# The second tile of x asked for directly behind the first, with new instruction orders on all engines

## The chip, the cores and the metric

The kernel runs on the 8 cores of one Trainium2 chip, each core on its own 512 of 4096 tokens, with no traffic between the cores. The metric is the time of one execution in microseconds of the slowest core.

Each core has five engines that run instruction streams of their own and meet only at semaphores: TensorE (PE, with its weight loads PEld), VectorE (DVE), ScalarE (ACT), GpSimd (POOL) and SyncE (SP). In this kernel SP issues every data transfer.

## The reference, cut to what matters

```python
x = x + attention(layernorm(x), W_qkv, W_out, b_out)
x = x + moe(layernorm(x), gate_w, W1, W2, W3, Ws1, Ws2, Ws3)

# attention, for every token by itself (heads against heads, 16 heads of 16):
qkv = (x @ W_qkv).reshape(b, s, 3, 16, 16)
w = softmax(einsum('bshd,bsHd->bshH', q, k) / 4)
out = einsum('bshH,bsHd->bshd', w, v).reshape(b, s, 256) @ W_out + b_out

# moe: 16 experts of 176 rows, top 2 of 4 groups, top 4 experts, and a shared one of 352 rows
combine = gate(x)                          # sigmoid, group and expert choice, weights
g = silu(x @ W1.T) * (x @ W3.T) * combine  # all 16 experts are computed for all tokens
y = g @ W2.T
z = silu(x @ Ws1.T) * (x @ Ws3.T) @ Ws2.T
```

x is (4, 1024, 256) in float32, and so are the weights. Attention mixes only the heads of one token, so tokens are independent.

## The kernel before, in words

A core's 512 tokens are 4 tiles of 128 (t = 0 to 3). Tiles 0 and 1 go through attention first, then the expert stage of the pair 0/1 begins, and attention of tiles 2 and 3 is woven into it; then comes the expert stage of the pair 2/3.

Attention of tile t, in the names of the code. `statistics`, `moments`, `centred` and `variance` (VectorE, norm 0) make the centred tile `xn` and the variance. `inverse_deviation` (GpSimd) makes the row factor `rstd`. `n1_transposed` (TensorE) and `n1_out` (ScalarE) put the transposed tile into `nt`. `qk(t, 0)`, `qk(t, 1)` and `values(t)` are the products for q, k and v, and `qk_out`, `values_out` (ScalarE) bring them out, scaled by `rstd`. `qk_transposed` and `v_transposed` (VectorE) rearrange them. Then follow `dots(t)`, `maximum`, `shift`, `score_transposed`, `softmax_exp`, `v_grouped`, `values_grouped`, `attended`, `divided`, `att_transposed`, `at_out` and `projection`. The second layernorm (norm 1) ends with `normalised`, `n2_transposed`, `n2_hi` and `n2_lo`.

The expert stage is made of 26 units, 4 of them shared and 22 routed. In unit k TensorE does `up(k, 0)` and `up(k, 1)`; `silu(k)` (ScalarE), `scaled(k)` (GpSimd), `gated(k)` (VectorE), `g_split(k)` (ScalarE) and `g_rest(k)` (VectorE) follow, and then `down(k)`. Every expert weight is used as a high and a low part: `split_piece(k)` on ScalarE makes the high part of piece k (36 pieces in all) and `split_piece(k)` on GpSimd the low part. A piece must have landed for that.

The order of the work on each engine is a list of calls written out by hand, one list for each engine. An engine takes its calls strictly in that order, and each call waits for the semaphores that it needs. So the order of a list also sets who waits behind whom:

- SP asks for x of tile 0, the q weights `load(0)`, the k weights `load(1)`, x of tile 1, the v weights `load(2)`, the bias, W_out `load(3)`, pieces, x of tiles 2 and 3, and the other pieces. From the seventh load on, load n waits until load n-6 has landed.
- VectorE begins with `statistics(0, 0)` and `statistics(0, 1)`, and only behind these come `moments(0, 0)`, `moments(0, 1)`, `centred(0)`. `statistics(0, 1)` waits for x of tile 1.
- GpSimd has `inverse_deviation(0, 0)`, `split_piece(0)`, and then `inverse_deviation(0, 1)`; `split_piece(0)` waits for ScalarE's `split_piece(0)`.
- TensorE begins with four `filler` products whose result is never used, and has three single `filler(1)` later: one before `attended(0, 0)`, one before `n2_transposed(0)` and one before `up(0, 0)`.

```python
def statistics(norm, t):
    if norm == 0:
        dve.wait_ge(x_in[min(t, 2)], 16)
...
def qk(t, s):
...
    if t == 0:
        wait_load(pe, s)
```

Lines of the profile: 216 the loads of weights, 218 and 221 x of tiles 0 and 1, 244 ScalarE's and 489 GpSimd's `split_piece`, 250 `n1_out`, 259 `qk_out`, 304 `x1_out`, 495 `inverse_deviation`, 624 `statistics`, 641 `centred`, 675 `maximum`, 997 shared `up`, 1013 the products with `w_att` (q, k, v, W_out), 1022 `n1_transposed` and `n2_transposed`, 1042 `filler`, 1074 `dots`, 1086 `v_grouped`, 1098 `attended`, 1108 `att_transposed`, 1118 the residual in `projection`, 1159 routed `up`, 1187 and 1203 `down`.

Of the kernel before, what the change touches and what calls it, by code (L numbers as in the profile page):

```python
# [78 lines left out]
def build(nc, x, weights, b_out, out):  # L79
    with ExitStack() as ctx:  # L80
# [126 lines left out]
        def _(sp):  # L207
# [30 lines left out]
        def _(act):  # L238
# [128 lines left out]
            at_out(0)  # L367
            values_grouped(1)
            split_piece(11)
            softmax_exp(1, 0)  # L370
            x1_out(0)
            split_piece(12)
            softmax_exp(1, 1)
            n2_hi(0)
            split_piece(13)
            split_piece(14)
# [3 lines left out]
            split_piece(15)  # L380
            x1_out(1)
            split_piece(16)
            g_split(0)
            n2_hi(1)
            split_piece(17)
            n1_out(2)
            spread_out(0)
            silu(1)
            router_exp(1)
            split_piece(18)  # L390
            g_split(1)
            qk_out(2, 0)
            split_piece(19)
            n1_out(3)
            silu(2)
            split_piece(20)
            qk_out(2, 1)
            values_out(2)
            spread_out(1)
            g_split(2)  # L400
            split_piece(21)
            silu(3)
            split_piece(22)
            values_grouped(2)
            g_split(3)
            silu(4)
            split_piece(23)
            qk_out(3, 0)
            split_piece(24)
            softmax_exp(2, 0)  # L410
            split_piece(25)
# [4 lines left out]
            g_split(5)  # L416
            split_piece(26)
            qk_out(3, 1)
            g_split(6)
            values_out(3)  # L420
            split_piece(27)
            silu(7)
            split_piece(28)
            at_out(2)
            x1_out(2)
            split_piece(29)
            g_split(7)
            silu(8)
            split_piece(30)
            silu(9)  # L430
            g_split(8)
            split_piece(31)
            split_piece(32)
            split_piece(33)
            g_split(9)
            n2_hi(2)
            silu(10)
            softmax_exp(3, 0)
            values_grouped(3)
            g_split(10)  # L440
            split_piece(34)
            softmax_exp(3, 1)
            silu(11)
            g_split(11)
            silu(12)
            split_piece(35)
# [10 lines left out]
            g_split(14)  # L457
            silu(15)
            spread_out(3)
            silu(16)  # L460
            g_split(15)
# [9 lines left out]
            silu(21)  # L471
            silu(22)
            g_split(21)
# [3 lines left out]
            silu(24)  # L477
            silu(25)
            g_split(24)
# [3 lines left out]
        def _(pool):  # L483
# [56 lines left out]
            split_piece(12)  # L540
            scaled(2)
            split_piece(13)
            split_piece(14)
            scaled(3)
            add_bias(2)
            split_piece(15)
            scaled(4)
            add_bias(3)
# [5 lines left out]
            scaled(6)  # L554
            split_piece(20)
            split_piece(21)
            split_piece(22)
            scaled(7)
            split_piece(23)
            split_piece(24)  # L560
            split_piece(25)
            scaled(8)
            split_piece(26)
# [3 lines left out]
            inverse_deviation(1, 2)  # L567
            split_piece(29)
            split_piece(30)
            scaled(10)  # L570
            split_piece(31)
            split_piece(32)
            split_piece(33)
            split_piece(34)
            scaled(11)
# [16 lines left out]
        def _(dve):  # L592
# [256 lines left out]
            gated(0)  # L849
            routing(0, 8)  # L850
            routing(0, 9)
            normalised(1)
            g_rest(0)
            n2_lo(1)
            routing(0, 10)
# [544 lines left out]
```

## Time and profile before

| | us |
|---|---|
| median of 3 runs | 171.33 (171.2 to 173.63) |
| the profiled execution's own time | 171.32 |
| its span, slowest core (core 2) | 169.5 |
| the spans of its 8 cores | 167.6 to 169.5 |
| mean granted TensorE clock, share of full speed | 0.99 on core 3, 0.98 on the other seven |
| TensorE busy | 154.2 (91% of the span) |

The span runs from a core's first to its last instruction; 1.8 us of the execution's own time lie outside it. In the rows below times are in us from the start of the span, "idle before" is the time for which the engine stood before that instruction, and behind "<-" stands what ended it. PE is TensorE, PEld its weight loads.

### The profile page before, as it was taken

The page shows a single profiled execution, that of the slowest core. Times are in us where ns is not written, and L with a number is a line of the kernel's source. Part 1 is how long each engine was busy: PE and PEld are TensorE (multiplying, and loading weights), DVE is VectorE, ACT ScalarE, POOL GpSimd, SP SyncE. Part 2 cuts the span into 40 slices and gives each one's busy share as a digit, 9 for nine tenths or more (in the row PEclk, how much of TensorE's full clock was granted, in tenths as well). Part 3 has the DMA queues.
Part 4 walks back from the last instruction along what each step waited for, and adds up shares of the span by engine and source line. Part 5 has one row for each costly group of instructions (what it writes and reads, how often), then busy time and mean ns, then how long its engine had stood idle before and what let it go on. Part 6 is the DMA issues. An engine that isn't in the chain of part 4 may idle for free.

```text
span 169.5 us, 3600 instructions; the slowest of 8 cores (167.6 to 169.5 us)
## 1 busy us (share of the span) xinstructions
PE 154.2 (91%) x1412; PEld 142.2 (84%) x1412; DVE 89.4 (53%) x224; ACT 82.2 (48%) x152; POOL 84.2 (50%) x82
## 2 busy tenths in 40 slices
PE   6289878787999999999999999989999999999983
PEld 5066667476999999999999999959989999999972
DVE  5216986686386855347357526686334242342342
ACT  3025896467675659364526954644123232322320
POOL 5010991117984969589898984200333333323320
PEclk9999985899999999999999999999999999999999
DMA  6899999999200000000000000001000000000001
GB/s 114 204 301 310 280 281 297 248 277 273 104 4 0 4 0 0 4 2 0 0 4 0 6 0 0 4 0 62 0 6 0 0 0 4 0 0 4 0 0 62
DMA packets 6898, 12.10 MB, mean 71 GB/s; under 512 B 737, under 2 KB 1762, under 8 KB 6882
## 3 DMA queue, kind: packets, MB, share of 16 engines
q1 hardware_dynamic: 6882, 11.88, 24.7%
q8 instruction: 11, 0.18, 0.5%
q14 instruction: 5, 0.04, 0.1%
HBM read 11.36 MB, written 0.52 MB: 70 GB/s over the span
## 4 chain that ended last, share of the span: by engine, by line
PE 77%; DVE 6%; ACT 6%; DMA 3%; issue 3%; POOL 2%; SPq 1%; DVEq 0%; ACTq 0%; POOLq 0%
PE hb L1159 35%; PE y L1203 9%; PE scores L1203 9%; PE scores L1013 6%; DMA xs<-x 3%; PE hb L997 3%; PE ops L1013 3%; PE scores L1074 2%; PE ops L1022 2%; PE ops L1108 2%; PE y L1187 1%; PE ops L1098 1%; ACT w_hi L244 1%; POOL w_lo L489 1%; PE ops L1118 1%
## 5 line engine op out<-in xcount | busy, mean ns | idle before, releaser
L1159 PE MATMUL hb<-xt,w_hi 128*128 128x256 f32 x352 | 57.3, 285 | 0.0
L507 POOL TENSOR_TENSOR g<-g,spread 128x512 f32<-128x512 f32 x22 | 28.4, 1289 | 49.5 <-ACT g L330 35.5
L489 POOL TENSOR_TENSOR w_lo<-loaded,w_hi 128x512 fp32r<-128x512 f32 (+3 forms) x36 | 46.8, 1325 | 7.3 <-ACT w_hi L244 7.3
L1159 PEld LDWEIGHTS hb<-xt,w_hi 128*128 128x128 f32 x352 | 48.0, 189 | 0.2
L1159 PE MATMUL hb<-xt,w_lo 128*128 128x256 f32 x176 | 35.1, 280 | 0.0
L340 ACT ACTIVATE g_hi<-hb 128x512 fp32r<-128x512 f32 (+1 forms) x26 | 15.1, 580 | 32.4 <-DVE hb L773 17.1
L779 DVE TENSOR_TENSOR g_lo<-hb,g_hi 128x512 fp32r<-128x512 f32 (+1 forms) x26 | 17.4, 669 | 24.0 <-ACT g_hi L340 23.8
L1159 PEld LDWEIGHTS hb<-xt,w_lo 128*128 128x128 f32 x176 | 27.1, 189 | 0.0
L773 DVE TENSOR_TENSOR hb<-hb,g 128x512 f32<-128x512 f32 x22 | 15.3, 696 | 20.1 <-POOL g L507 10.5
L330 ACT ACTIVATE g<-hb 128x512 f32<-128x512 f32 (+1 forms) x26 | 15.0, 577 | 22.0 <-PE hb L1159 14.7
L244 ACT ACTIVATE w_hi<-loaded 128x512 fp32r<-128x512 f32 (+3 forms) x36 | 21.9, 641 | 0.0
L495 POOL TENSOR_TENSOR rstd<-var,neg_half 128x1 f32<-128x1 f32 x8 | 4.5, 561 | 20.2 <-DVE var L635 20.2
L1203 PE MATMUL scores<-w_hi,g_hi 128*128 128x256 f32 x44 | 11.0, 284 | 1.0 <-ACT g_hi L340 1.0
L662 DVE STREAM_TRANSPOSE work<-work 128x512 f32<-128x512 f32 x8 | 8.5, 1058 | 6.5 <-ACT work L259 6.5
L1203 PE MATMUL y<-w_hi,g_hi 128*128 128x256 f32 x44 | 11.7, 300 | 0.0
L1013 PE MATMUL scores<-w_att,nt 128*128 128x256 f32 x36 | 11.1, 444 | 0.5 <-ACT nt L250 0.5
L1203 PE MATMUL y<-w_lo,g_hi 128*128 128x256 f32 x44 | 10.8, 281 | 0.0
L1203 PE MATMUL scores<-w_lo,g_hi 128*128 128x256 f32 x44 | 10.8, 280 | 0.0
L1203 PEld LDWEIGHTS scores<-w_hi,g_hi 128*128 128x128 f32 x44 | 8.3, 188 | 1.4 <-ACT g_hi L340 1.4
L1013 PEld LDWEIGHTS scores<-w_att,nt 128*128 128x128 f32 x36 | 7.6, 229 | 1.8 <-ACT nt L250 0.9
L1203 PEld LDWEIGHTS y<-w_hi,g_hi 128*128 128x128 f32 x44 | 8.3, 189 | 0.3
L1203 PEld LDWEIGHTS y<-w_lo,g_hi 128*128 128x128 f32 x44 | 8.3, 188 | 0.1
(134 smaller groups left out, 236.0 us busy)
## 6 DMA issues: line engine op xcount, KB each, us to landing
loaded<-weights SPq DMA_DIRECT2D x33, 256.0 KB, 5.8
w_att<-weights SPq DMA_DIRECT2D x4, 256.0 KB, 5.7
loaded<-weights SPq DMA_DIRECT2D x1, 384.0 KB, 8.6
loaded<-weights SPq DMA_DIRECT2D x1, 368.0 KB, 7.1
loaded<-weights SPq DMA_DIRECT2D x1, 352.0 KB, 7.7
xs<-x SPq DMA_DIRECT2D x2, 128.0 KB, 4.1
xs<-x SPq DMA_DIRECT2D x1, 256.0 KB, 9.1
out<-xs SPq DMA_DIRECT2D x1, 256.0 KB, 2.2
```

The lines of the kernel that those rows point to most:

```text
L244: copy(w_hi[:, piece_cols(k)], loaded[k][:], ACT.Copy).then_inc(piece_hi, 1)
L330: copy(g[:, :n], bank_of(k, 0)[:, :n], ACT.Silu).then_inc(silu_done, 1)
L340: copy(g_hi[:, :n], bank_of(k, part)[:, :n], ACT.Copy).then_inc(ghi_done, 1)
L489: tt(w_lo[:, piece_cols(k)], loaded[k][:], w_hi[:, piece_cols(k)].bitcast(F32), ALU.subtract).then_inc(piece_lo_p, 1)
L507: tt(g[:], g[:], spread[UNITS[k][1]][:].rearrange("p q t -> p (q t)"), ALU.mult).then_inc(scaled_done, 1)
L662: vec.transpose(qkvt_of[t % 2][:, s].rearrange("p t h -> p h t"), qkv[:, s]).then_inc(qkt_done, 1)
L773: vec.tensor_tensor(h3[:], h3[:], g[:], ALU.mult).then_inc(g_done, 1)
L779: vec.tensor_tensor(g_lo[:, :n], bank_of(k, part)[:, :n], g_hi[:, :n].bitcast(F32), ALU.subtract).then_inc(glo_done, 1)
L997: last = mm(to, left(lp, k), right(rp, k), start=start and k == 0, stop=stop and k == KD - 1, skip_group_check=True)
L1013: last = mm(to, left[:, k * P:(k + 1) * P], w_att[:, n * ATT + k * D:n * ATT + (k + 1) * D], start=k == 0, stop=stop and k == KD - 1, skip ...
L1159: last = mm(bank[:, q * PT:(q + 1) * PT], w[:, first:first + P], xt[p][:, part, k2, :], start=w is w_hi and part == 0 and k2 == 0, stop=w ...
L1203: return mm(y_at[2 * p + t], gp[:, q * PT + t * P:q * PT + (t + 1) * P], wp[:, at + q * D:at + (q + 1) * D], start=False, stop=stop, skip_ ...
```

## The change

SP asks for x of tile 1 directly behind x of tile 0, ahead of the q and k weights. No instruction is added to VectorE, ScalarE, GpSimd or SP and none is taken away; TensorE has two of its `filler(1)` less. All five lists of calls are reordered. The parts of the diff that the prediction speaks of:

```diff
@@ SP
             sp.dma_start(xs[0], x_v[0]).then_inc(x_in[0], 16)
+            sp.dma_start(xs[1], x_v[1]).then_inc(x_in[1], 16)
             load(0)
             load(1)
-            sp.dma_start(xs[1], x_v[1]).then_inc(x_in[1], 16)
             load(2)
@@ ScalarE
             values_out(0)
+            bias_out()
             n1_out(1)
-            bias_out()
             split_piece(0)
+            qk_out(1, 0)
+            softmax_exp(0, 0)
             split_piece(1)
-            split_piece(2)
-            split_piece(3)
-            qk_out(1, 0)
-            split_piece(4)
-            split_piece(5)
-            softmax_exp(0, 0)
             qk_out(1, 1)
             values_grouped(0)
             softmax_exp(0, 1)
             values_out(1)
+            split_piece(2)
+            split_piece(3)
+            split_piece(4)
+            split_piece(5)
+            at_out(0)
             split_piece(6)
             split_piece(7)
             split_piece(8)
+            softmax_exp(1, 0)
+            values_grouped(1)
+            x1_out(0)
+            softmax_exp(1, 1)
+            n2_hi(0)
...
@@ GpSimd
             inverse_deviation(0, 0)
+            inverse_deviation(0, 1)
+            add_bias(0)
             split_piece(0)
-            inverse_deviation(0, 1)
             split_piece(1)
+            add_bias(1)
             split_piece(2)
-            add_bias(0)
+            inverse_deviation(1, 0)
             split_piece(3)
             split_piece(4)
-            add_bias(1)
-            inverse_deviation(1, 0)
-            inverse_deviation(0, 2)
-            inverse_deviation(0, 3)
-            inverse_deviation(1, 1)
             split_piece(5)
             split_piece(6)
             split_piece(7)
+            inverse_deviation(1, 1)
             split_piece(8)
             split_piece(9)
+            inverse_deviation(0, 2)
...
@@ VectorE
             statistics(0, 0)
+            moments(0, 0)
             statistics(0, 1)
-            moments(0, 0)
+            centred(0)
             moments(0, 1)
-            centred(0)
+            variance(0, 0)
             centred(1)
-            variance(0, 0)
-            variance(0, 1)
             qk_transposed(0, 0)
             qk_transposed(0, 1)
+            variance(0, 1)
             v_transposed(0)
-            statistics(0, 2)
             maximum(0)
             shift(0, 0)
             score_transposed(0, 0)
+            shift(0, 1)
             qk_transposed(1, 0)
-            shift(0, 1)
             score_transposed(0, 1)
...
@@ TensorE
             qk(0, 1)
-            n1_transposed(1)
             values(0)
             bias_spread()
             dots(0)
+            n1_transposed(1)
             qk(1, 0)
             qk(1, 1)
             v_grouped(0)
             values(1)
-            filler(1)
             attended(0, 0)
             attended(0, 1)
             dots(1)
             att_transposed(0)
+            filler(1)
+            projection(0)
             v_grouped(1)
-            projection(0)
             attended(1, 0)
-            filler(1)
             n2_transposed(0)
             attended(1, 1)
-            filler(1)
             up(0, 0)
...
             up(1, 1)
+            qk(2, 0)
+            qk(2, 1)
+            g_transposed(1)
             up(2, 0)
-            qk(2, 0)
-            g_transposed(1)
+            values(2)
+            down(1)
+            up(2, 1)
...
             up(22, 1)
             down(21)
             up(23, 0)
+            up(23, 1)
             down(22)
-            up(23, 1)
             up(24, 0)
+            down(23)
             up(24, 1)
             up(25, 0)
-            down(23)
             up(25, 1)
             down(24)
             down(25)
```

VectorE's `finish_first()`, which adds the result of the pair 0/1, also moves: from before `g_rest(13)` to behind `gated(17)`.

## Rows read from the trace of the kernel before

**Rows 1.** The page: TensorE's busy time, its clock in 40 slices, and GpSimd's low parts.
```profile
PE 154.2 (91%) x1412; PEld 142.2 (84%) x1412; DVE 89.4 (53%) x224; ACT 82.2 (48%) x152; POOL 84.2 (50%) x82
...
PEclk9999985899999999999999999999999999999999
...
L489 POOL TENSOR_TENSOR w_lo<-loaded,w_hi 128x512 fp32r<-128x512 f32 (+3 forms) x36 | 46.8, 1325 | 7.3 <-ACT w_hi L244 7.3
```

**Rows 2.** Stretches, core 2: length, busy (count) of PE, PEld, DVE, ACT, POOL; clock, DMA.
```profile
25.00:35.00 10.00, 8.17 (x69) 5.99 (x62) 6.72 (x15) 5.93 (x13) 1.80 (x3) 0.70 0.99 276
...
45.00:110.00 65.00, 64.83 (x664) 62.66 (x663) 38.20 (x86) 40.69 (x73) 50.56 (x43) 1.00 0.01 2
110.00:124.30 14.30, 13.05 (x97) 11.62 (x95) 8.01 (x40) 5.74 (x11) 1.74 (x2) 1.00 0.06 19
```

**Rows 3.** The chain that ended last, core 2: start, length, what.
```profile
2.11 5.38 DMA xs<-x
...
18.41 0.56 POOL rstd L495
```

**Rows 4.** SP's queue in order of time, core 2: start, length, what.
```profile
0.74 0.38 SPq L218 DMA_DIRECT2D xs<-x  x1
1.18 0.89 SPq L216 DMA_DIRECT2D w_att<-weights  x2
```

**Rows 5.** Transfers issued at 0.7 and 1.2, at 1.6, at 2.1 and 2.6: last number, us to landing.
```profile
w_att<-weights SPq DMA_DIRECT2D x1, 256.0 KB, 3.7
xs<-x SPq DMA_DIRECT2D x1, 128.0 KB, 2.7
...
w_att<-weights SPq DMA_DIRECT2D x1, 256.0 KB, 5.4
...
w_att<-weights SPq DMA_DIRECT2D x1, 256.0 KB, 6.0
xs<-x SPq DMA_DIRECT2D x1, 128.0 KB, 5.4
```

**Rows 6.** TensorE in order of time, core 2: start, length, line, what, count.
```profile
1.57 3.78 PE L1042 MATMUL pa<-ident 128*128 128x256 f32 x8 [1.57 <-POOL ident L512]
8.46 0.69 PE L1022 MATMUL ops<-ident,xn 128*128 128x128 f32 x2 [3.12 <-DVE xn L641]
9.63 3.78 PE L1013 MATMUL scores<-w_att,nt 128*128 128x256 f32 x8 [0.47 <-ACT nt L250]
...
13.63 1.18 PE L1013 MATMUL scores<-w_att,nt 128*128 128x256 f32 x4
...
15.51 1.46 PE L1074 MATMUL scores<-work 32*64 32x64 f32 x64
...
25.70 1.22 PE L1108 MATMUL ops<-perm,att 128*128 128x128 f32 x4 [0.35 <-DVE att L703]
...
33.34 0.44 PE L1022 MATMUL ops<-ident,xm 128*128 128x128 f32 x2 [1.23 <-DVE xm L647]
```

**Rows 7.** The same 128x256 products with w_att at 9.6 and at 16.9: count, busy, mean.
```profile
L1013 PE MATMUL scores<-w_att,nt 128*128 128x256 f32 x8 | 3.8, 654 | 0.5 <-ACT nt L250 0.5
...
L1013 PE MATMUL hb<-w_att,nt 128*128 128x256 f32 x8 | 2.0, 392 | 0.0
```

**Rows 8.** VectorE in order of time, core 2.
```profile
17.04 1.22 DVE L675 TENSOR_REDUCE top<-scores 128x16 f32<-128x1024 f32 x1 [0.36 <-PE scores L1074]
...
25.22 0.42 DVE L703 TENSOR_TENSOR att<-xm,ops 128x256 f32<-128x256 f32 x1
```

**Rows 9.** Span of core 3, and its TensorE in order of time.
```profile
core 3: 167.6 us, clock 0.990
...
24.57 0.71 PE L1108 MATMUL ops<-perm,att 128*128 128x128 f32 x4 [0.80 <-DVE att L703]
...
27.75 0.59 PE L1013 MATMUL ops<-w_att,at 128*128 128x256 f32 x2 [1.30 <-issue]
...
31.38 0.44 PE L1022 MATMUL ops<-ident,xm 128*128 128x128 f32 x2 [1.36 <-DVE xm L647]
```

More of the change, by code:

```diff
@@ L379, in _ @@
             silu(0)
-            split_piece(15)
             x1_out(1)
-            split_piece(16)
+            split_piece(11)
             g_split(0)
             n2_hi(1)
+            n1_out(2)
+            split_piece(12)
+            silu(1)
+            spread_out(0)
+            router_exp(1)
+            split_piece(13)
+            qk_out(2, 0)
+            split_piece(14)
+            g_split(1)
+            split_piece(15)
+            silu(2)
+            split_piece(16)
+            values_out(2)
+            qk_out(2, 1)
+            spread_out(1)
+            g_split(2)
             split_piece(17)
[L386 to L389, printed above, removed]
+            silu(3)
             split_piece(18)
-            g_split(1)
-            qk_out(2, 0)
             split_piece(19)
             n1_out(3)
-            silu(2)
+            silu(4)
+            g_split(3)
             split_piece(20)
[L397 to L400, printed above, removed]
             split_piece(21)
-            silu(3)
             split_piece(22)
+            softmax_exp(2, 0)
+            split_piece(23)
             values_grouped(2)
[L405 to L411, printed above, removed]
             g_split(4)
@@ L540, in _ @@
             split_piece(12)
+            add_bias(2)
+            split_piece(13)
             scaled(2)
[L542 removed]
             split_piece(14)
             scaled(3)
[L545 removed]
+            inverse_deviation(0, 3)
+            scaled(4)
             split_piece(15)
[L547 to L548 removed]
             split_piece(16)
@@ L561, in _ @@
             split_piece(25)
+            scaled(7)
+            split_piece(26)
             scaled(8)
-            split_piece(26)
+            inverse_deviation(1, 2)
             split_piece(27)
@@ L566, in _ @@
             scaled(9)
-            inverse_deviation(1, 2)
             split_piece(29)
+            scaled(10)
             split_piece(30)
-            scaled(10)
             split_piece(31)
@@ L832, in _ @@
             divided(1, 2)
+            statistics(0, 3)
             routing(0, 0)
             routing(0, 1)
-            moments(0, 3)
             routing(0, 2)
@@ L838, in _ @@
             routing(0, 4)
-            variance(0, 2)
-            variance(0, 3)
+            moments(0, 2)
             routing(0, 5)
             centred(2)
-            routing(0, 6)
-            centred(3)
             statistics(1, 1)
-            routing(0, 7)
             moments(1, 1)
@@ L849, in _ @@
             gated(0)
+            routing(0, 6)
+            routing(0, 7)
+            normalised(1)
             routing(0, 8)
             routing(0, 9)
-            normalised(1)
             g_rest(0)
             n2_lo(1)
+            variance(0, 2)
             routing(0, 10)
+            moments(0, 3)
             routing(0, 11)
             routing(0, 12)
+            variance(0, 3)
             routing(0, 13)
@@ L862, in _ @@
             routing(1, 2)
+            qk_transposed(2, 0)
             routing(1, 3)
@@ L925, in _ @@
             statistics(1, 3)
+            moments(1, 3)
             routing(2, 0)
@@ L928, in _ @@
             routing(2, 2)
-            moments(1, 3)
+            variance(1, 3)
             routing(2, 3)
-            variance(1, 3)
             routing(2, 4)
@@ L1270, in _ @@
             up(4, 1)
+            v_grouped(2)
+            down(3)
             qk(3, 0)
-            down(3)
+            qk(3, 1)
             up(5, 0)
-            qk(3, 1)
+            attended(2, 0)
+            down(4)
             up(5, 1)
-            attended(2, 0)
             attended(2, 1)
-            down(4)
             up(6, 0)
@@ L1281, in _ @@
             down(5)
+            up(7, 0)
+            up(7, 1)
             values(3)
-            up(7, 0)
             att_transposed(2)
-            up(7, 1)
-            projection(2)
             down(6)
             up(8, 0)
+            projection(2)
+            dots(3)
+            down(7)
             up(8, 1)
-            dots(3)
             up(9, 0)
-            down(7)
             up(9, 1)
-            down(8)
             n2_transposed(2)
             up(10, 0)
+            v_grouped(3)
+            down(8)
             up(10, 1)
-            v_grouped(3)
             down(9)
             up(11, 0)
-            down(10)
+            up(11, 1)
             attended(3, 0)
             attended(3, 1)
-            up(11, 1)
+            down(10)
             up(12, 0)
+            att_transposed(3)
             up(12, 1)
-            att_transposed(3)
             up(13, 0)
```

131 lines of the change are left out of this document (59 added, 72 removed).

## The prediction

> **What bounds the kernel now.** I read the page first. TensorE is busy 154.2 of 169.5 us [rows 1], so the question is where its 15 us of idle time lie and where its busy time runs slow. The stretches answer the first: from 45 to 110 us it is busy 64.83 of 65, and from 110 to 124.3 it stands 1.25 us [rows 2]. So almost all idle time lies ahead of 45 us, and behind that point the kernel is a fixed amount of TensorE work. Whatever the start gives should move the end one for one. Two cores of the same execution bear this out: core 3 reaches `n2_transposed(0)` at 31.38, core 2 at 33.34 [rows 6, 9], 1.96 us apart, and their spans, 167.6 and 169.5, are 1.9 us apart.
>
> The chain of waits tells what the start waits for. Its longest link is the transfer of tile 1's x, 2.11 to 7.49 [rows 3]. Tile 0 does not need that x. It had landed itself at 0.74 + 2.7 = 3.4 [rows 4, 5]. But VectorE takes `statistics(0, 1)` ahead of `moments(0, 0)` and `centred(0)`, so tile 0 stands until tile 1 has landed. TensorE's fillers end at 1.57 + 3.78 = 5.35 and `n1_transposed(0)` starts only at 8.46 [rows 6]. That idle time has a second price. The eight products at 9.63 take 3.78 us, a mean of 654 ns, and the same eight at 16.9 take 2.0 us, 392 ns each [rows 7], so the first ones ran at the lower of the clock's two levels (1.2 instead of 2.4 GHz). The granted clock on the page reads 9 there [rows 1]; its record evidently begins later, and I go by the durations. Four products at 13.63 take 1.18 [rows 6]; there the clock had risen.
>
> **The transfers.** q weights landed at 1.18 + 3.7 = 4.9, k at 1.6 + 5.4 = 7.0, tile 1 at 2.1 + 5.4 = 7.5 and v at 2.6 + 6.0 = 8.6 [rows 4, 5]. In the new order tile 1 is issued at 1.12 (the end of the first issue). It can't land before 1.12 + 2.7 = 3.8. It should not land after 4.9, when twice the bytes, issued at that place, had landed. I take 4.2, nearer to the lower end because it carries half the bytes. The q weights then come behind 128 KB more. Between 4.9 and 7.0 the queue delivered 256 KB, so they land at about 5.9. The k weights land when the same three transfers had landed before, at 7.5, and v stays at 8.6. All other transfers keep their places; the seventh load waits for the q weights and so goes out 1 us later, with over 1 MB still queued ahead of it, which hides it.
>
> The DMA engines are full (share 0.99, 276 GB/s from 25 to 35 us [rows 2]), so what one transfer gains another loses. The Trainium skill says the same ("DMA: Bandwidth & Descriptors", section "Issuing engines are not separate DMA queues": all transfers run on the same 16 engines and interleave). By that rule tile 1's gain is the q weights' loss, 0.3 us by the page's 436 GB/s as an estimate and 1.0 us by the rows; the sum would be the same by either, because the q weights aren't wanted before 6.5.
>
> **Step 1: up to `dots(0)`.** VectorE has `moments(0, 0)` done before tile 1 lands, then `statistics(0, 1)` and `centred(0)`. Before, landing to first transpose took 8.46 - 7.49 = 0.97 us with moments included; from 4.2 that gives 5.2 at the latest, so the fillers' end at 5.35 binds and `n1_transposed(0)` starts 3.1 us earlier. Tile 1 may land as late as 4.4 for free; later than that costs one for one. q follows 1.17 later as before (9.63 - 8.46), at 6.5, and its weights (5.9) are there with 0.6 us to spare. Each product is 1.9 us at the low clock and 1.0 at the high one. TensorE's work now runs from 1.57 with only a 0.5 us gap, where before 3.1 us lay idle between fillers and transpose, so I let the clock rise during q or k. With an early rise the weights bind: k at 7.5 to 8.5, v from 8.6. With none v starts at 6.5 + 3.8 = 10.3. Before it started at 13.63, and `dots(0)` at 15.51. `n1_transposed(1)` no longer stands ahead of v (0.2 us). So `dots(0)` gains 5.0 with an early rise; if all three run slow it gains 13.63 - 10.3 = 3.3 less the 0.7 by which a slow v product (1.9) exceeds the 1.18 of before, that is 2.6. I take 4.4: k starts at the low clock, v at the high.
>
> **Step 2: `dots(0)` to `att_transposed(0)`.** VectorE works through this without rest: `maximum(0)` starts at 17.04 and `att` is written at 25.22 + 0.42 = 25.64 [rows 8], 8.6 us. The same eleven instructions stand there in the new order. Before, GpSimd held tile 1's `rstd` behind its first low part, until 18.41 + 0.56 = 18.97 [rows 3], and `qk_out(1, 0)` waited for it. That wait goes, as `inverse_deviation(0, 1)` is ahead of the split, but VectorE's own row of work is late next, so I credit nothing. `n1_transposed(1)` now comes behind `dots(0)`: transpose 0.4, `n1_out` 0.5, product 1.0, `qk_out` 0.5, together 2.4 us, against some 3.3 us of VectorE's `maximum`, two shifts and a transposition ahead of `qk_transposed(1, 0)`. So it is covered by 0.9 us; at the low clock by nothing. `values_out(1)` sits behind two group copies and an exponential on ScalarE, and I count 0.3 us of waiting for it (0 to 0.5).
>
> **Step 3: `att_transposed(0)` to `n2_transposed(0)`.** It took 33.34 - 25.70 = 7.6 us on core 2 [rows 6], with the clock down (0.70 in the mean from 25 to 35 [rows 2]) and `v_grouped(1)` ahead of the projection. On core 3, whose clock stayed up, it took 31.38 - 24.57 = 6.8, in which the projection stood 1.30 us for nothing that the profile shows [rows 9]; 5.5 without. In the new order the projection comes first, behind one filler that fills the wait for `at_out`. I get transposes 0.7, copy and filler 0.6, projection with residual 1.5, statistics to `rstd` 1.7, the rest of ScalarE's row and `normalised` 1.1: 5.6 at the high clock, and about 1.8 more if the TensorE parts run slow. The gain is 2.0 or 0.2. Seven of eight cores have the lower mean clock, so I take 0.9.
>
> **Step 4: to the expert stage and the end.** The two fillers taken out (0.7 us each) lay beside VectorE's and ScalarE's work; their end decided nothing except up to 0.3 us before `up(0, 0)`. GpSimd now does the low parts of pieces 3 to 7 (5 x 1.3 = 6.6 us [rows 1]) between the `inverse_deviation` of the second norm for tile 0 and that for tile 1, where it used to stand idle. If tile 1's variance is ready within that time, it waits for the piece in hand and those behind it: 0 to 1.3 us for one. From 45 us on nothing is added, so all that is gained arrives at the end. The reorderings there only swap products that TensorE does anyway. In its tail `down(23)` now comes before `up(24, 1)`, which leaves one product less to cover the last `silu`-`scaled`-`gated` chain, while `g_split(24)` comes sooner; I work out about 0.6 us of idle time where 0.75 was. All this is 0, with 0.6 to either side.
>
> **Sum.** 4.4 - 0.3 + 0.9 + 0 = 5.0 us. The profiled execution took 171.32 (1.8 outside its span), the median is 171.33, so 166.3 us.
>
> **The rivals.**
> *Fast clock.* The clock rises in the q product and does not fall later: 5.0 + 2.0 - 0.3 - 0.4 for waits on other engines = 6.3, 165.0 us. For it speaks core 3 of before. Against it: it must hold on all eight cores.
> *Part of it.* k and v run slow, or tile 1 lands at 4.9 and more, and the clock falls again: 2.6 + 0.2 + 0.2 = 3.0, 168.3 us. For it: x of tile 0, issued first, needed until 3.4, and tile 1 is behind it.
> *No gain.* The stage from 33 to 45 us, where attention of tile 1, the gate of tile 0 and the first expert products alternate, has another order on all engines, and a wait there could take it all back: 171 us. Against it: the new order puts q and k of tile 2 (1.7 us), which wait for nothing late, ahead of `up(2, 0)`.
> *Slower, by the clock.* Without the filler ahead of `attended(0, 0)` TensorE has only short, narrow products between `values(1)` and `att_transposed(0)`, some 4 us. In the stretch from 25 to 35 us the granted clock was 0.70 behind such a quiet spell [rows 2]. If it falls there and stays down through the first expert products, the next 20 us, which hold some 16 us of TensorE work by the 8.17 in 10 there, need 16 more, of which half lies beside other waits: +8 against -5.0, 174.3 us. It decides from about 10 us of low clock on. For it: the two fillers less. Against it: before, one fall cost core 2 only some 2 us against core 3, and the expert products are dense. The Trainium skill has the rule behind this rival ("TensorE: Matmul & The Clock Gate", section "HAM oscillation — how this bites in real kernels": idle gaps throttle TensorE again and the next work starts cold). By that rule the removed filler is a loss and the closed gap at 5.35 a gain; the trace shows both effects, with 0.70 and with 654 against 392 ns.
>
> **How the numbers follow.** Forecast 166.3 with its own spread of 165.5 to 167.4: 0.50. Fast clock 165.0: 0.18. Part 168.3: 0.17. No gain: 0.09. Slower: 0.06. The range takes in the fast case and the middle of the partial one, 164.5 to 168.5. Two per cent, about what a measurement of this kernel tells from no change, is 3.4 us, the point 167.9. Faster by more than that are the forecast, the fast case and under half of the partial one: 0.75. Within it the rest of the partial one and most of no gain: 0.18. Slower 0.07.
>
> **What would show it.** The first `n1_transposed` on TensorE at 5.4 instead of 8.46, x of tile 1 landed by 4.4, `dots(0)` near 11.1, `att_transposed(0)` near 21.6, `n2_transposed(0)` near 28.3, all in the slowest core, and then 5 us all the way to the last product. The steps are wrong if q starts after 7, if any weights are what `qk` or `values` wait for by over 0.5 us, if the clock is still low at `dots(0)`, or if TensorE stands for over 2 us between 28 and 42.

## The result, and the profile after

The changed kernel takes 167.09 us (median of all 4 runs), the kernel before 171.31: a ratio of 0.970, with a 95% interval of 0.961 to 0.980. The forecast was 166.3. In some executions the cores of one die run at a lower clock and the time is several per cent longer; these, and a run more than 1.5% above the fastest of its kernel, are left out of the ratios and of the single times below, which leaves 166.27, 166.56 and 167.61 for the changed kernel. The profiled execution took 166.27, of which 1.8 us lie outside the span of 164.5, as before. Its spans are 164.5 on core 7, 164.0 on core 1 and 162.6 to 162.8 on the other six.

TensorE is busy 3.1 us less than in [rows 1], and on core 7 the granted clock reads full in every slice. From the page of the changed kernel:

```profile
PE 151.1 (92%) x1408; PEld 139.5 (85%) x1408; DVE 89.4 (54%) x224; ACT 82.6 (50%) x152; POOL 84.4 (51%) x82
PEclk9999999999999999999999999999999999999999
```

The windows of core 7 answer to [rows 2]. TensorE's clock from 25 to 35 us was 0.70 and is 1.00; GpSimd is busy 7.02 us there instead of 1.80, the low parts that now stand early. From 45 to 110 us TensorE is as full as before (64.64 of 65 us).

```profile
25.00:35.00 10.00, 7.40 (x64) 5.66 (x62) 7.64 (x28) 7.43 (x16) 7.02 (x7) 1.00 0.99 285
45.00:110.00 65.00, 64.64 (x658) 61.49 (x657) 38.12 (x88) 40.08 (x75) 43.87 (x37) 1.00 0.01 2
```

The chain of waits answers to [rows 3]. The transfer of tile 1 is gone from it, and another has taken its place, that of the q weights. Slowest core (start, us, what):

```profile
1.17 0.42 SPq L219
1.59 0.05 issue
1.64 5.49 DMA w_att<-weights
7.13 0.14 issue
7.27 3.77 PE scores L1013 x8
```

TensorE on the slowest core, where [rows 6] are the same instructions before: the first transpose starts at 5.64 instead of 8.46, `dots(0)` (L1074) at 12.74 instead of 15.51, `att_transposed(0)` (L1108) at 22.99 instead of 25.70, `n2_transposed(0)` (L1022 from `xm`) at 28.34 instead of 33.34. q, k and v are one group of twelve, as no transpose stands between them now. Further lines of the code in the rows from here on: 269 `values_out`, 280 `values_grouped`, 285 `softmax_exp`, 299 `at_out`, 647 `normalised`, 662 `qk_transposed`, 670 `v_transposed`, 703 the last part of `divided`.

```profile
5.64 0.69 PE L1022 MATMUL ops<-ident,xn 128*128 128x128 f32 x2 [0.30 <-DVE xn L641]
7.27 4.77 PE L1013 MATMUL scores<-w_att,nt 128*128 128x256 f32 x12 [0.94 <-DMA w_att<-weights]
...
12.74 1.46 PE L1074 MATMUL scores<-work 32*64 32x64 f32 x64
...
19.55 1.25 PE L1098 MATMUL ops<-work,vg 128*64 128x64 f32 x32 [1.20 <-ACT vg L280]
20.73 1.48 PE L1074 MATMUL hb<-work 32*64 32x64 f32 x64
22.99 0.71 PE L1108 MATMUL ops<-perm,att 128*128 128x128 f32 x4 [0.79 <-DVE att L703]
23.54 0.60 PE L1042 MATMUL pa<-ident 128*128 128x256 f32 x2
24.18 1.13 PE L1013 MATMUL ops<-w_att,at 128*128 128x256 f32 x4
...
28.34 0.44 PE L1022 MATMUL ops<-ident,xm 128*128 128x128 f32 x2 [0.46 <-DVE xm L647]
```

Core 0 of the same execution shows what is special about core 7. The same twelve matmuls take 3.06 us there and 4.77 here, and `dots(0)` comes at 10.54:

```profile
6.78 3.06 PE L1013 MATMUL scores<-w_att,nt 128*128 128x256 f32 x12 [0.47 <-ACT nt L250]
...
10.54 1.47 PE L1074 MATMUL scores<-work 32*64 32x64 f32 x64
```

On the six cores with spans up to 162.8 the twelve take 3.1 to 3.7 us; on cores 1 and 7 they take 4.82 and 4.77, and those two cores end last. Before, eight of these matmuls took 3.78 us at 1.2 GHz and four 1.0 at 2.4 GHz [rows 7], together 4.8: so q and k ran at 1.2 GHz on cores 1 and 7 and v at 2.4. ScalarE's copies of q, k and v on core 7 agree: k's follows q's by 1.7 us, v's follows k's by 1.0.

```profile
9.41 0.47 ACT L259 ACTIVATE work<-scores,rstd 128x256 f32<-128x256 f32 x1 [2.66 <-PE scores L1013]
11.11 0.47 ACT L259 ACTIVATE work<-scores,rstd 128x256 f32<-128x256 f32 x1 [1.23 <-PE scores L1013]
12.12 0.47 ACT L269 ACTIVATE work<-scores,rstd 128x256 f32<-128x256 f32 x1 [0.54 <-PE scores L1013]
```

VectorE's part of step 2 on core 7, to compare with [rows 8]: `maximum(0)` starts at 14.27, and `att` is written at 22.52 + 0.42 = 22.94, 8.7 us later.

```profile
14.27 1.23 DVE L675 TENSOR_REDUCE top<-scores 128x16 f32<-128x1024 f32 x1 [0.59 <-PE scores L1074]
...
22.52 0.42 DVE L703 TENSOR_TENSOR att<-xm,ops 128x256 f32<-128x256 f32 x1
```

The start of `n2_transposed(0)`, 28.34 on core 7 and 26.12 to 27.83 on the others, again sets the end. From it to the end of the span are 136.2 us on core 7, 136.0 on core 0, and before 136.2 on cores 2 and 3 [rows 6, 9].

| step, slowest core | before | after | gain | predicted |
|---|---|---|---|---|
| 1: start to `dots(0)` | 15.51 | 12.74 | 2.8 | 4.4 |
| 2: to `att_transposed(0)` | 10.19 | 10.25 | -0.1 | -0.3 |
| 3: to `n2_transposed(0)` | 7.64 | 5.35 | 2.3 | 0.9 |
| 4: to the end of the span | 136.2 | 136.2 | 0 | 0 |
| sum | 169.5 | 164.5 | 5.0 | 5.0 |

The sum came as forecast, but of its terms one was 1.6 too high and another 1.4 too low; that the two cancel is luck. The experiments say which part of the change each belongs to.

### The profile page after: what moved, and what is told of

It reads as the page before. It is cut to its first block, busy times and chain, and to the rows that moved or that the text cites. A ratio compares the mean times of both kernels' runs of the same rounds, so it can differ in the third digit from the quotient of the medians.

```text
span 164.5 us, 3592 instructions; the slowest of 8 cores (162.6 to 164.5 us)
## 1 busy us (share of the span) xinstructions
PE 151.1 (92%) x1408; PEld 139.5 (85%) x1408; DVE 89.4 (54%) x224; ACT 82.6 (50%) x152; POOL 84.4 (51%) x82
## 4 chain that ended last, share of the span: by engine, by line
PE 80%; DVE 7%; ACT 3%; DMA 3%; issue 2%; POOL 1%; SPq 0%; DVEq 0%; ACTq 0%
PE hb L1159 38%; PE y L1203 10%; PE scores L1203 9%; PE scores L1013 5%; DMA w_att<-weights 3%; PE hb L997 3%; PE scores L1074 3%; PE ops L1013 2%; PE ops L1108 1%; PE scores L1187 1%; PE y L1187 1%; PE ops L1098 1%; DVE work L681 1%; PE ops L1022 1%; POOL w_lo L489 1%
## 5 line engine op out<-in xcount | busy, mean ns | idle before, releaser
L340 ACT ACTIVATE g_hi<-hb 128x512 fp32r<-128x512 f32 (+1 forms) x26 | 15.1, 582 | 35.7 <-DVE hb L773 19.3
L244 ACT ACTIVATE w_hi<-loaded 128x512 fp32r<-128x512 f32 (+3 forms) x36 | 21.9, 642 | 0.0
L1013 PE MATMUL scores<-w_att,nt 128*128 128x256 f32 x36 | 10.6, 444 | 0.9 <-DMA w_att<-weights 0.9
```

The source lines that it names most:

```text
L244: copy(w_hi[:, piece_cols(k)], loaded[k][:], ACT.Copy).then_inc(piece_hi, 1)
L340: copy(g_hi[:, :n], bank_of(k, part)[:, :n], ACT.Copy).then_inc(ghi_done, 1)
L1013: last = mm(to, left[:, k * P:(k + 1) * P], w_att[:, n * ATT + k * D:n * ATT + (k + 1) * D], start=k == 0, stop=stop and k == KD - 1, skip ...
```

## The experiments

Each ratio is to the kernel before, run on the same chip.

### e1: the transfer alone

The kernel before, with one edit:

```diff
             sp.dma_start(xs[0], x_v[0]).then_inc(x_in[0], 16)
+            sp.dma_start(xs[1], x_v[1]).then_inc(x_in[1], 16)
             load(0)
             load(1)
-            sp.dma_start(xs[1], x_v[1]).then_inc(x_in[1], 16)
```

> The kernel before with the one transfer moved and every list of calls as before. Theory (the transfer opens the start, the lists let the gain through): the first n1_transposed starts at 5.4 to 6, but ScalarE has its first four high parts ahead of qk_out(1, 0), and the fourth piece lands only near 15, so attention stops again behind them: att_transposed(0) at 23 to 24.5 instead of 25.70, in all 168 to 169. Rival (the transfer is all of it): 166 to 167, as the changed kernel. Rival (without the lists it is worth nothing): 171.

Measured: 169.50 to 170.16 us, ratio 0.990 (0.986 to 0.994), a gain of 1.6 us; the 168 to 169 expected was too low, though attention does stop again. `dots(0)` came 5 us earlier, at 10.47 on the slowest core, and `att_transposed(0)` only 0.7, at 24.99. Step 2 took 14.5 us instead of 10.2. VectorE shows the first of the waits in it: `statistics(0, 2)`, which the old list has ahead of `maximum(0)` (L675), waits for the next tiles' x.

```profile
10.36 1.05 DVE L670 STREAM_TRANSPOSE work<-work 128x512 f32<-128x512 f32 x1
14.81 0.43 DVE L624 BATCH_NORM_STATS2 stats<-xs 128x6 f32<-128x256 f32 x1 [3.39 <-DMA xs<-x]
15.15 1.21 DVE L675 TENSOR_REDUCE top<-scores 128x16 f32<-128x1024 f32 x1
```

ScalarE shows the second. Six high parts (L244) stand ahead of `softmax_exp(0, 0)` (L285), and three of them wait 0.90 to 1.50 us for their piece to land; the exponential's input was there at 17.83, and it starts at 18.96.

```profile
13.31 0.84 ACT L244 ACTIVATE w_hi<-loaded 128x768 fp32r<-128x768 f32 x1 [0.90 <-DMA loaded<-weights]
15.41 0.63 ACT L244 ACTIVATE w_hi<-loaded 128x512 fp32r<-128x512 f32 x1 [1.25 <-DMA loaded<-weights]
...
18.42 0.63 ACT L244 ACTIVATE w_hi<-loaded 128x512 fp32r<-128x512 f32 x1 [1.50 <-DMA loaded<-weights]
18.96 0.61 ACT L285 ACTIVATE work<-work 128x512 f32<-128x512 f32 x1
```

TensorE then stands 5.21 us, and what follows runs slow: `att_transposed(0)` takes 1.22 us for what takes 0.71 at the high clock, the projection 1.91 for 1.13.

```profile
20.80 1.97 PE L1098 MATMUL ops<-work,vg 128*64 128x64 f32 x32 [5.21 <-ACT vg L280]
22.71 2.35 PE L1074 MATMUL hb<-work 32*64 32x64 f32 x64
24.99 1.22 PE L1108 MATMUL ops<-perm,att 128*128 128x128 f32 x4
...
26.86 1.91 PE L1013 MATMUL ops<-w_att,at 128*128 128x256 f32 x4
```

In the kernel before, `maximum(0)` started at 17.04 [rows 8], long after that x had landed (at 14.6 there), and none of the six high parts waited for its piece. The waits were there in its lists and cost nothing, because tile 0 was later than they.

### e2: the lists alone

The changed kernel, with SP's order of before:

```diff
             sp.dma_start(xs[0], x_v[0]).then_inc(x_in[0], 16)
-            sp.dma_start(xs[1], x_v[1]).then_inc(x_in[1], 16)
             load(0)
             load(1)
+            sp.dma_start(xs[1], x_v[1]).then_inc(x_in[1], 16)
```

> The changed kernel's lists of calls with x of tile 1 behind the q and k weights as before. Theory: n1_transposed(0) waits for x of tile 1 until about 8.3, dots(0) stays near 15, and only the part between att_transposed(0) and n2_transposed(0) gains some 2 us: 168.5 to 170. Rival (the lists alone do it): 166 to 167. Rival (the lists are worth nothing without the transfer): 171 to 172.

Measured: 169.54, 169.93 and 170.85 us, ratio 0.992 (0.986 to 0.998), a gain of 1.3 us. Core 7, one of the two slowest:

```profile
8.45 0.69 PE L1022 MATMUL ops<-ident,xn 128*128 128x128 f32 x2 [3.10 <-DVE xn L641]
9.61 5.15 PE L1013 MATMUL scores<-w_att,nt 128*128 128x256 f32 x12 [0.47 <-ACT nt L250]
...
15.46 1.46 PE L1074 MATMUL scores<-work 32*64 32x64 f32 x64
...
26.29 0.71 PE L1108 MATMUL ops<-perm,att 128*128 128x128 f32 x4 [0.78 <-DVE att L703]
...
31.63 0.44 PE L1022 MATMUL ops<-ident,xm 128*128 128x128 f32 x2 [0.46 <-DVE xm L647]
```

Here `n1_transposed(0)` waits for tile 1 as before and step 1 gives nothing (15.46). Step 3, at 31.63 - 26.29 = 5.34 us, is the 5.35 of the changed kernel: that gain is the lists' alone. The transfer alone gives 1.6 us and the lists alone 1.3; both together give 4.7, and 5.4 on the chip on which e1 and e2 ran (e4). The rest comes only when both are there.

### e3, e12: tile 0 ahead of tile 1 on VectorE, the transfer where it was

The changed kernel with SP's order of before, as in e2, and on VectorE:

```diff
             statistics(0, 0)
             moments(0, 0)
-            statistics(0, 1)
             centred(0)
-            moments(0, 1)
             variance(0, 0)
+            statistics(0, 1)
+            moments(0, 1)
             centred(1)
```

> As the lists-only kernel, but VectorE takes moments(0, 0), centred(0) and variance(0, 0) ahead of statistics(0, 1), so tile 0 needs no x of tile 1, and the q and k weights keep their places ahead of it. Theory (the stop was VectorE's order; the transfer is only one way round it, and it pays with later q weights): q starts near 6.3 with its weights there at 4.9 to 5.5, the 0.9 us wait for them in the changed kernel is gone, 165.5 to 166.5, same as or up to 1 us better than the changed kernel. Rival (tile 1's x is needed early for its own sake): over 167.5.

Measured: 164.68, 164.86 and 165.72 us, ratio 0.963 (0.957 to 0.968), 6 us faster than before without moving any transfer, and better than the 165.5 to 166.5 expected. Core 7, the earliest of the eight:

```profile
4.94 0.38 PE L1022 MATMUL ops<-ident,xn 128*128 128x128 f32 x2
5.80 3.09 PE L1013 MATMUL scores<-w_att,nt 128*128 128x256 f32 x12 [0.47 <-ACT nt L250]
...
9.74 1.47 PE L1074 MATMUL scores<-work 32*64 32x64 f32 x64 [0.23 <-DVE work L662]
...
19.98 0.71 PE L1108 MATMUL ops<-perm,att 128*128 128x128 f32 x4 [0.78 <-DVE att L703]
```

The transpose comes directly behind the fillers, the q weights, ahead in the queue again, are there in time, and all eight cores do the twelve matmuls in 2.9 to 3.7 us. So it was tile 0's place behind tile 1 in VectorE's list that held the start back; an early tile 1 takes that wait away too, and makes a smaller one for the q weights. Two cores still came late to 163.9: their clock reads 0.50 from 28 to 32 us, and from `n2_transposed(0)` to the end they take 138.3 us instead of 136.1 to 136.5.

e12 is the same kernel again.

> The tile-0-first kernel again, as the comparison for the one with the filler: 164.7 to 165.7, and below the changed kernel's 165.5 to 167.6.

Measured: 164.48, 164.83 and 166.10 us, ratio 0.967 (0.962 to 0.972), all spans 161.6 to 162.7 in the profile.

### e4: the changed kernel again

> The changed kernel again, to compare the others with on the same chip. 166.2 to 167.6; the slowest core should again be one in which q, k and v all run at the low clock.

Measured: 165.47 and 166.2 us, ratio 0.967 (0.961 to 0.973), one of the two below the range expected. Cores 1, 3, 5 and 7 had spans of 163.9 to 164.4, and on these the twelve matmuls took 4.7 to 4.9 us; the others, with 162.2 to 162.9, had 3.1 to 3.3. So the late cores are again those whose q and k ran at the low clock (v did not, as on core 7 above), with other cores on the late side than in the first profile. The six runs of e3 and e12 have a mean of 165.1 us and the five of the changed kernel 166.4; the intervals overlap, so tile 0 first is the best version found, but its lead is likely and not shown.

### e5: statistics(0, 2) later, on top of e1

```diff
             v_transposed(0)
-            statistics(0, 2)
             maximum(0)
...
             normalised(0)
+            statistics(0, 2)
             statistics(0, 3)
...
             routing(0, 1)
+            moments(0, 2)
             moments(0, 3)
```

`moments(0, 2)`, which needs these statistics, moves with them from ahead of `score_transposed(1, 1)`.

> The swap-only kernel with one thing more: VectorE's statistics(0, 2), which in it stood 3.39 us ahead of maximum(0) for x of tile 2, comes behind normalised(0). Theory (ScalarE's high parts are the next stop, and they end attention's wait by themselves): maximum(0) starts at about 12 instead of 15.15, yet softmax_exp(0, 0) stays behind the sixth piece at 18 to 19 and att_transposed(0) at 23.5 to 25; 169 to 169.7, no more than 0.5 us gained. Rival (VectorE's wait for tile 2 was what ate the gain): 166.5 to 167.5.

Measured: 169.3 to 170.7 us, ratio 0.991 (0.988 to 0.994), against 0.990 of e1. `att_transposed(0)` comes at 22.8 to 24.5 instead of 23.6 to 25.0, and next to nothing of it reaches the end, as expected: removing VectorE's wait alone is not enough. The opposite case, with ScalarE's high parts moved and `statistics(0, 2)` left, was not run.

### e6: ScalarE's and GpSimd's places too

On top of e5: on ScalarE `split_piece(1)` behind `softmax_exp(0, 0)` and `split_piece(2)` to `(5)` behind `values_out(1)`, as in the changed kernel; on GpSimd `inverse_deviation(0, 1)` ahead of `split_piece(0)`.

> The kernel before this one, and also ScalarE's pieces 1 to 5 where the changed kernel has them (only piece 0 ahead of qk_out(1, 0), only piece 1 ahead of qk_out(1, 1)), and GpSimd's inverse_deviation(0, 1) ahead of its first low part. Theory (these few moves are what lets the early start through to att_transposed(0)): att_transposed(0) at 21 to 23 as in the changed kernel, the projection still behind v_grouped(1), so 167 to 168.3. Rival (a new order on TensorE is needed too): 169 or more.

Measured: ratio 0.991 (0.986 to 0.995), seven runs of 169.9 to 170.4 us and two of 168.4 and 168.5. Step 2 is repaired, with 20.70 - 10.46 = 10.2 us on core 0; whether the moves on ScalarE or the one on GpSimd did it is not shown, as they were made together. The time missed the expectation. The spans say why:

```profile
core 3: 164.7 us, clock 0.990
core 4: 164.1 us, clock 1.000
core 5: 168.6 us, clock 0.958
core 6: 168.2 us, clock 0.957
```

On ScalarE nine high parts now stand in a row ahead of `at_out(0)`, and the projection waits for that; on core 0:

```profile
20.70 0.71 PE L1108 MATMUL ops<-perm,att 128*128 128x128 f32 x4 [0.78 <-DVE att L703]
...
23.48 1.13 PE L1013 MATMUL ops<-w_att,at 128*128 128x256 f32 x4 [1.63 <-ACT at L299]
```

Cores 0 and 4 stay at the high clock all through that and end first. On cores 1, 2, 5 and 6, whose spans are 168.1 to 168.6, it had fallen already: `dots(1)` takes 1.8 to 2.2 us there and 1.47 on the other four. It fell behind the wait of `attended(0, 0)` for the group copy, which all eight cores have alike (1.68 or 1.69 us). Core 5 in windows of 4 us (busy us of PE, PEld, DVE, ACT, POOL, then the clock, DMA share and GB/s):

```profile
20.00:24.00 4.00, 3.48 (x86) 3.08 (x83) 3.62 (x6) 4.00 (x8) 2.94 (x3) 0.67 0.97 240
24.00:28.00 4.00, 3.29 (x10) 2.20 (x8) 1.19 (x2) 3.26 (x8) 2.71 (x3) 0.50 1.00 301
28.00:32.00 4.00, 3.61 (x29) 2.13 (x30) 3.13 (x8) 1.82 (x5) 0.55 (x1) 0.50 1.02 283
```

It is 3.3 us behind core 0 at `n2_transposed(0)` (30.99 and 27.65) and 4.9 at the end. Core 5 had been 2.0 behind at `attended(0, 0)`; of the 4.9, then, 2.9 us came behind that wait, with the lower clock, within one kernel and one execution.

### e9, e10: the next waits behind that

e9 is e6 with `at_out(0)` behind `split_piece(5)`, its place in the changed kernel.

> The three-moves kernel with ScalarE's at_out(0) behind piece 5 instead of piece 10. In the trace of the three-moves kernel nine high parts in a row (18.17 to 23.16 on core 0) stood ahead of it and TensorE waited 1.63 us for it. Theory (that was a stop of my own making): 1 to 1.6 us less on every core, 167.5 to 168.7, the cores with the low clock in this part still 3 us or more behind the others. Rival (the clock decides alone): as before, 169.5 to 170.5.

Measured: 167.82 to 170.24 us, three of four runs within the range expected, ratio 0.987 (0.982 to 0.993); the interval overlaps that of e6, so a gain is likely and not shown. The projection no longer waits; `attended(1, 0)` now waits up to 2.93 us for `softmax_exp(1, 0)`, which stands behind `split_piece(6)` to `(11)` on ScalarE. e10 adds three of TensorE's places: `n1_transposed(1)` behind `dots(0)`, and a filler (moved from ahead of `n2_transposed(0)`) and `projection(0)` ahead of `v_grouped(1)` (with `bias_out` ahead of `n1_out(1)` on ScalarE).

> The kernel before this one, and TensorE's n1_transposed(1) behind dots(0), its projection(0) ahead of v_grouped(1) with the filler moved between att_transposed(0) and projection(0), bias_out ahead of n1_out(1) on ScalarE. All lists behind tile 0's projection are still those of before. Theory (the changed kernel's gain is all made in the first 28 us, and the reordering of the expert stage and the tail is worth nothing): the clock stays up, 166 to 167, as the changed kernel within 0.7 us. Rival (the later lists matter): 167.5 or more with n2_transposed(0) as early as in the changed kernel.

Measured: 168.25 to 170.21 us, ratio 0.991 (0.988 to 0.995). The expectation fell: e10 gained nothing on e9. On core 0 the third wait is still there, and behind it the clock is low; `n2_transposed(0)` takes 0.69 us for two products that take 0.44 in the changed kernel.

```profile
22.46 1.13 PE L1013 MATMUL ops<-w_att,at 128*128 128x256 f32 x4
...
26.96 1.12 PE L1098 MATMUL y<-work,vg 128*64 128x64 f32 x16 [2.50 <-ACT work L285]
28.02 0.69 PE L1022 MATMUL ops<-ident,xm 128*128 128x128 f32 x2
```

Step 3 is 28.02 - 21.28 = 6.7 us here and 5.35 in the changed kernel, where `attended(1, 0)` waits 1.02. That wait ends with ScalarE's `softmax_exp(1, 0)`, ahead of which this list has six high parts and the changed kernel's three; moving it was not tried by itself, and other lists differ too, so its share stays open. What e10 does show is the worth of the later lists: on core 7, where the clock stayed up, `n2_transposed(0)` to the end takes 136.1 us with the old ones, as in the changed kernel, and about 138.3 on the five cores where `attended(1, 0)` ran slow.

### e7: no fillers at the start

```diff
             pe.wait_ge(consts, 3)
-            for n in range(4):
-                filler(n)
             n1_transposed(0)
```

> The changed kernel without the four filler products at the start (they compute nothing that is used). Theory (what sets the slowest core is whether TensorE's clock has risen by the q product, and the fillers without a gap behind them raise it): q, k and v take 4.7 us or more on nearly all cores, dots(0) near 12.5 on all, the spans of the fast cores move up to the slowest one's, 167 to 168.5. Rival (the clock at the start is worth nothing, the weights' landing binds): as the changed kernel within 0.5 us.

Measured on the changed kernel less its four leading fillers: 166.91, 166.94 and 167.03 us, ratio 0.974 (0.969 to 0.980), just below the theory's range (167) and at the edge of the rival's. All cores do the twelve matmuls in 4.2 to 5.5 us, so without fillers the clock rises late on every core. The transpose starts 0.3 to 0.4 us sooner in the mean of the eight cores (4.94 against 5.23 and 5.34 in the two profiles with fillers), which pays part of it back. What is left to the fillers is about 0.5 us by the means (166.9 against 166.4), within the two intervals.

### e8: the two later fillers put back

```diff
             values(1)
+            filler(1)
             attended(0, 0)
...
             attended(1, 1)
+            filler(1)
             up(0, 0)
```

> The changed kernel with the two fillers put back, ahead of attended(0, 0) and ahead of up(0, 0). The prediction's rival (without them the clock falls in the expert stage) would show here as a gain; theory (the clock stays up in the changed kernel's trace from the dots on, on all 8 cores but for one): the same within 0.5 us, and up to 0.4 slower if the filler ahead of up(0, 0) lies on the path.

Measured on the changed kernel with both: 165.39 and 167.17 us, ratio 0.979 (0.971 to 0.987). No gain from putting them back; whether they cost something the spread doesn't tell.

### e11: a filler between the first transpose and q, on top of e3

```diff
             n1_transposed(0)
+            filler(1)
             qk(0, 0)
```

> The tile-0-first kernel with one filler between n1_transposed(0) and qk(0, 0), where TensorE waits 0.47 us for the copy. Theory (the clock rises once the work at the start has no gap): q, k and v in 2.9 to 3.5 us on all cores, at most 0.3 us gained: 164.5 to 165.5. Rival (a filler in a gap delays what follows at the low clock): up to 0.5 us slower.

Measured: 164.59, 165.65 and 166.76 us, ratio 0.970 (0.964 to 0.975), against 0.967 of e12 beside it. No gain: in e3's order the clock has already risen in q, and the late core of this profile lost its time later.

## Why the prediction was right in its sum and wrong in two of its terms

**Step 1, predicted 4.4, measured 2.8 on the slowest core.** The start at 5.35 was nearly right: tile 1's x had landed at 4.9 on core 7 (VectorE waited 0.80 us for it) and at 4.0 to 4.9 on the others, past the 4.4 that I had called free, and the transpose started at 5.64. The first part that failed is "they land at about 5.9", of the q weights, with the 0.6 us to spare that rested on it. On core 7 they landed at 1.64 + 5.49 = 7.13, TensorE waited 0.94 us for them, and q started at 7.27 instead of 6.5: 0.8 us of the 1.6. The mean delay was not so far off: I had said 1.0 us, and over the eight cores the landing moved from 4.8 to 6.4 in the mean, and from 4.5 (e2, e3) to 6.0 (e1, e4). Half a microsecond of these 1.5 to 1.6 us is no more than the later issue (1.64 instead of 1.18). But the cores differ, 5.9 to 7.1 in this profile, and I had worked from one core's rows and taken its figure for the latest. What makes core 7 the latest is not shown; the k weights, issued 0.5 us behind the q weights and landing at 8.0, are under way at the same time. The Trainium skill's rule, named in the prediction ("DMA: Bandwidth & Descriptors", section "Issuing engines are not separate DMA queues"), says that transfers interleave, and the trace agrees: q's from 1.64 to 7.13 and k's from 2.1 to 8.0 overlap.

The second part is the clock. I let it rise so that q, k and v take about 3.9 us together (6.5 to 10.4, for `dots(0)` at 11.1). On six cores they took 3.1 to 3.7 (gain 4.6 to 5.0, `dots(0)` at 10.5 to 10.9). On cores 1 and 7 q and k ran slow nearly to the end, 4.8 us in all: the other 0.9 us of the 1.6. My own alternative, all three products slow, gave 2.6, near the 2.8 of core 7 (3.3 on core 1), but not by that way: v ran at the high clock, and q started 0.8 us late. As the slowest core is the metric, these cores were the case that counted. I had noted "it must hold on all eight cores" against the rival with the fast clock and had not held it against my own term.

**Step 2, predicted -0.3, measured -0.1.** The mechanism held: VectorE's "same eleven instructions" from `maximum(0)` to `att` set this step, with 8.7 us against 8.6 before. The 0.3 us for `values_out(1)` did not come: `v_transposed(1)` waits 0.38 us for it, and 0.37 before. The wait of `attended(0, 0)` for the group copy (1.20 us on core 7) is larger than 0.3 but lies beside VectorE's work. What the prediction does not see is why the lists had to change for this. The old ones have `statistics(0, 2)` ahead of `maximum(0)`, outside the eleven, and six high parts ahead of `softmax_exp(0, 0)`. e1 shows what that costs once tile 0 is early: step 2 takes 4.3 us more, the slow matmuls behind the wait included. With e6's moves `att_transposed(0)` comes at 20.2 to 22.7, as in the changed kernel. I had credited the lists with nothing for step 2; without them most of step 1 would have been lost in it.

**Step 3, predicted 0.9, measured 2.3.** The term was a middle of two cases, 2.0 with the clock up and 0.2 with it down. The first came: 5.35 us against my 5.6 at the high clock. The step that failed is "Seven of eight cores have the lower mean clock, so I take 0.9": I had carried the low clock of seven cores before over to the changed kernel as a chance. Before, it fell on these seven ahead of the step, in `dots(1)` (1.8 to 1.95 us against 1.47 on core 3), behind a wait of 1.6 us for the group copy. In the changed kernel that wait is at most 1.2 us, and `dots(1)` takes 1.47 or 1.48 on all eight cores. e2 takes 5.34 for the step with the lists alone on core 7. e6 and e10 keep other parts of ScalarE's old list, have waits of up to 1.6 and 2.5 us in the same step, and the clock falls in it or just behind it on six and on seven cores.

**Step 4, predicted 0, measured 0.** From `n2_transposed(0)` to the end are 136.0 to 136.5 us before, after and in e8, and on the six cores of e3 whose clock stays up. The 6.6 us of low parts moved forward on GpSimd and the two fillers less showed nowhere.

**The rivals.** *Fast clock* (165.0) came true nearly on six of eight cores, whose spans of 162.6 to 162.8 would give 164.5 (on core 0 the clock was down again from 12 to 16 us, 0.62, and step 2 took 10.9 us). *Part of it* (168.3) was near in its first term on two cores and wrong in the others. *No gain* fell: from 28 to 42 us TensorE stands 2.1 us in all, in waits of at most 0.6 us, and step 4 lost nothing by it. *Slower, by the clock*, fell for the changed kernel: the clock of core 7 reads 1.00 from 25 to 35 us, and e8 gains nothing by the fillers. Its mechanism is real all the same and struck e1, e6 and e10, behind gaps of 1.7 to 5.2 us. The Trainium skill's rule for it ("TensorE: Matmul & The Clock Gate", section "HAM oscillation — how this bites in real kernels": work behind an idle gap starts cold) agrees with the 1.22 and 1.91 us in e1.

**The signs.** Of the four signs that the steps are wrong, the first two came, both of step 1: q started after 7 (7.27), and `qk` waited over 0.5 us for weights (0.94). The clock was not low at `dots(0)` (1.46 us). The last, over 2 us of standing between 28 and 42, came by 0.1 us and cost nothing.

## What to carry to other kernels

Before moving a transfer, look whether it is waited for by something that does not need it: here, with the new lists in place, a reordering on VectorE brought the gain to 6 us, and the earlier transfer to about 5. When one tile's work is made earlier, go through every engine's list for instructions that wait for something else and stand ahead of its next steps; they cost nothing before and take back the gain, here 3.4 of 5 us in e1, until they are moved as well. Work out each clock-dependent term for the worst core and not for the likely one, and count a gap on TensorE in mid-kernel at more than its length.

## What the runs showed of the hardware

- 128 KB put ahead of the 256 KB of q weights moved their landing by 1.6 us in the mean of eight cores (4.8 to 6.4; 1.5 in e1 and e4 against e2 and e3), 0.5 of it the later issue. The cores of one execution differ by 1.2 us in it (5.9 to 7.1), and the slowest core had the latest landing.
- Of two cores of one execution that start q within 0.1 us of each other (6.71 and 6.78), the one whose clock rose only behind k had `dots(0)` 1.7 us later (12.24 and 10.54) and ended 1.2 us later (164.0 and 162.8). Which cores are the late ones changes from run to run, though 1 and 7 were so in both profiles of the changed kernel.
- The page's record of the clock reads 9 from the first slice, in which twelve matmuls take 4.77 us on one core and 3.06 on another. Before the first rise only durations tell it.
- What stood ahead of a fall of the clock in `dots(1)`: in the nine profiles in which `attended(0, 0)` waits at most 1.2 us (after, e2 to e4, e7, e8, e10 to e12) `dots(1)` takes 1.47 or 1.48 us on all 72 cores. Where that wait is 1.6 to 1.7 us (before, e6, e9) it is slow, 1.8 to 2.2 us, on 14 of 24, and behind 2.2 to 5.2 us (e1, e5) on all 16.
- What decides at 1.6 to 1.7 us no run here tells. In e6 the four cores that come to `attended(0, 0)` at 16.7 to 17.6 kept their clock and the four at 18.9 to 19.3 lost it; but in e9 two of the three cores that lost it came at 16.8 and 16.9.
